# The silu half of a gated layer by Strassen's seven products in three of four token groups, with weight sums kept in HBM

**Profiler page.** The page is one execution under the profiler, slowest core; times in us unless marked ns, Lnnn a source line. Parts: engine busy times, 40 slices in busy tenths (PEclk is TensorE's granted clock), DMA queues, the critical chain, the costliest instruction groups (busy, mean ns, idle before and its releaser), DMA issues.

```text
span 5220.1 us, 62962 instructions; the slowest of 8 cores (5208.1 to 5220.1 us)
## 1 busy us (share of the span) xinstructions
PE 5125.5 (98%) x24240; PEld 2340.7 (45%) x24240; DVE 1342.1 (26%) x2114; ACT 1010.0 (19%) x1435; POOL 344.0 (7%) x426
## 2 busy tenths in 40 slices
PE   7989999999999999999999999999999999999999
PEld 3444444444444444444444444444444444444444
DVE  4372622222221023212211133113111232122113
ACT  2353421111100012111111022111111121111110
POOL 1040310000000011000000020000000110000002
PEclk9999999999999999999999999999999999999999
DMA  6061556999889544444444654444446454444445
GB/s 140 17 194 33 156 97 115 231 237 218 207 204 213 129 83 96 149 151 152 153 153 150 129 105 109 153 152 151 153 153 170 79 103 145 151 152 153 153 150 129
DMA packets 202187, 753.11 MB, mean 144 GB/s; under 512 B 23140, under 2 KB 25188, under 8 KB 192680
## 3 DMA queue, kind: packets, MB, share of 16 engines
q1 hardware_dynamic: 153792, 564.20, 33.8%
q0 software_dynamic: 42624, 176.41, 20.7%
q10 hardware_dynamic: 5480, 8.47, 0.5%
HBM read 766.00 MB, written 159.38 MB: 177 GB/s over the span
## 4 chain that ended last, share of the span: by engine, by line
PE 94%; DVE 2%; DMA 1%; issue 1%; ACT 0%; POOL 0%; DVEq 0%; ACTq 0%; SPq 0%; POOLq 0%
PE psb L593 44%; PE psb L558 17%; PE psb L533 8%; PE psb L526 8%; PE psb L631 7%; PE psb L311 2%; PE psb L344 2%; PE psb L331 2%; PE psb L606 1%; DMA wtk<-wkT 1%; DVE st L668 1%; PE psb L421 1%; DVE st L669 1%; DMA xp_hbm<-z 0%; DVE qf L742 0%
## 5 line engine op out<-in xcount | busy, mean ns | idle before, releaser
L593 PE MATMUL psb<-T,ring 128*128 128x512 bf16 x7680 | 1689.4, 379 | 0.0
L593 PEld LDWEIGHTS psb<-T,ring 128*128 128x128 bf16 x7680 | 751.5, 98 | 906.1
L533 PE MATMUL psb<-xnw,ring 128*128 128x512 bf16 x2048 | 485.4, 380 | 6.6 <-DVE Ra L931 6.6
L526 PE MATMUL psb<-xnw,ring 128*128 128x512 bf16 x2048 | 486.5, 381 | 2.5 <-ACT xT L1048 2.4
L558 PE MATMUL psb<-Ra,big 128*128 128x512 bf16 x1024 | 383.0, 379 | 0.0
L558 PE MATMUL psb<-Rc,big 128*128 128x512 bf16 x1024 | 383.0, 379 | 0.0
L558 PE MATMUL psb<-R,big 128*128 128x512 bf16 x1024 | 382.9, 379 | 0.0
L558 PE MATMUL psb<-Rb,big 128*128 128x512 bf16 x1024 | 382.9, 379 | 0.0
L1200 ACT ACTIVATE tmp<-psb 128x512 f32<-128x512 f32 x288 | 172.0, 597 | 1072.4 <-PE psb L593 1072.4
L921 DVE TENSOR_TENSOR ring<-big 128x2048 bf16<-128x2048 bf16 x160 | 188.1, 1221 | 631.7 <-DMA big<-h_t 448.6
L593 PE MATMUL psb<-Ra,ring 128*128 128x512 bf16 x1536 | 347.2, 379 | 0.0
(11 more groups left out here) (135 smaller groups left out, 3508.7 us busy)
## 6 DMA issues: line engine op xcount, KB each, us to landing
ring<-hs SPq DMA_DIRECT2D x672, 512.0 KB, 3.3
ring<-w_t POOLq DMA_DIRECT2D x184, 512.0 KB, 7.2
hs<-ring SPq DMA_DIRECT2D x160, 512.0 KB, 14.3
big<-h_t POOLq DMA_DIRECT2D x64, 1024.0 KB, 12.9
xr<-x SPq DMA_DIRECT2D x64, 512.0 KB, 7.0
hs<-big SPq DMA_DIRECT2D x64, 512.0 KB, 12.3
xp_hbm<-z SPq DMA_DIRECT2D x32, 512.0 KB, 7.6
xpr<-xp_hbm SPq DMA_DIRECT2D x32, 512.0 KB, 14.8
```

The source lines that it names most:

```text
L526: m = e.matmul(ps[p][:, :], b1[:, o:o + 128], xn_win(t, w, h, ic), start=(ic == 0), stop=(ic == NCH - 1))
L533: m = e.matmul(ps[p + 1][:, :], b2[:, o:o + 128], xn_win(t, w, h, ic), start=(ic == 0), stop=(ic == NCH - 1))
L593: m = e.matmul(ps[n % 8][:, :], wb[:, ic * 128:(ic + 1) * 128], src, start=(ic == 0 and pi < 5), stop=(ic == 15), skip_group_check=(pi >= 5))
```

**Old kernel.**

- time before, median of 2 runs: 5631.58 us (5455.28 to 5807.88)
- time of the profiled execution: 5221.65 us
- its span, slowest core: 5220.1 us (all cores: 5208.1 to 5220.1)
- mean granted TensorE clock: 0.994 to 0.996 of full speed
- PE busy: 98% of the span, 24240 matmuls
- DVE, ACT, POOL busy: 26%, 19%, 7%
- DMA: 144 GB/s mean
- chain that ended last: PE 94%; the gate (L526 and L533) 16%, hidden layers by products (L593) 44%, plain hidden layers (L558) 17%

**Task.**

```python
def _layernorm(x, axis=-1, eps=1e-5):
    m = jnp.mean(x, axis=axis, keepdims=True)
    v = jnp.var(x, axis=axis, keepdims=True)
    return (x - m) / jnp.sqrt(v + eps)
...
    def _L0_attn_ref(x, Wq, Wk, Wv, Wo, bo, Wf, bf):
        ...
        q = (x @ Wq).reshape(b, l, N_HEADS, HEAD_DIM)
        k = (x @ Wk).reshape(b, l, N_HEADS, HEAD_DIM)
        v = (x @ Wv).reshape(b, l, N_HEADS, HEAD_DIM)
        qf = jax.nn.relu(q @ Wf + bf)
        kf = jax.nn.relu(k @ Wf + bf)
        kv = jnp.einsum('blhf,blhd->bhfd', kf, v)
        out = jnp.einsum('blhf,bhfd->blhd', qf, kv)
        ...
        out = (out / normalizer).reshape(b, l, d)
        return out @ Wo + bo

    def _L0_ffn_ref(x, w1_w, w1_s, w2_w, w2_s, h1_w, h1_s, h2_w, h2_s, w3_w, w3_s):
        D_IN, D_HID = (1024, 4096)
        ...
        def _tlin(x, w, s):
            return jnp.einsum('bsi,oi->bso', x, w) * s
        h = jax.nn.silu(_tlin(x, w1_w, w1_s)) * _tlin(x, w2_w, w2_s)
        h = jax.nn.gelu(_tlin(h, h1_w, h1_s), approximate=False)
        h = jax.nn.gelu(_tlin(h, h2_w, h2_s), approximate=False)
        return _tlin(h, w3_w, w3_s)

    x = L0_attn_x            # 16 sequences of 2048 tokens, 1024 features
    x = x + _layernorm(_L0_attn_ref(_layernorm(x), ...))
    x = x + _layernorm(_L0_ffn_ref(_layernorm(x), ...))
```

**Patch.** In windows 1 to 3 the w1 half of the gate is computed by Strassen's seven products: for each of 16 blocks `q`, seven products of 4 matmuls give the four results (two blocks of 128 output features, two token halves) that took 4 x 8 matmuls. The w2 half stays plain (4 x 8 matmuls). ScalarE copies three products out of PSUM, DVE combines the seven into four tiles with six operations, ScalarE applies silu to them in place, and DVE multiplies them with w2's result. The five sums of w1 quadrants (and copies of two quadrants) are made by DVE in the gate of window 0, one block at a time, and stored by SyncE in a new HBM array `ws`; a ring slice of w1 in window 0 is now also held until its sums are made. Windows 1 to 3 load them in two slices for each block (2048 and 1536 columns), beside one slice of w2: 48 slices in place of 32. Five sums of the input's quadrants (`X`) are made by DVE ahead of the projection's evictions. The host lays out w1 and w2 in quadrants. The layernorm work of the window before and the sums `T` move to other places in the gate.

```diff
+    dr["ws"] = nc.dram_tensor("ws", [NQ, 128, NP * 512], BF16, kind="Internal")
...
+        ("X", [128, 4 * 2048], BF16, T0 + 160 * KB),
+        ("X4", [128, 2048], BF16, T0 + 44 * KB),
+        ("wsb", [128, 2 * NP * 512], BF16, T0 + 64 * KB),
...
+GATE_ORDER = ((3, 1, 0), (1, 0, 1), (2, 0, 0), (0, 1, 1))
+
+
+def w2_bank(m):
+    return 5 + m % 3
...
+    def gate_product(w, q, pi, wb):
+        n = (w - 1) * NQ + q
+        ti = (0, 1, -1, 2, -1, 3, 4)[pi]
+        if pi == 5:
+            e.wait_ge(S["gk"], 3 * n + 1)
+        elif pi == 6:
+            e.wait_ge(S["gk"], 3 * n + 2)
+        elif q == 0:
+            e.wait_ge(S["fs"], w * 16 - 7 + pi)
+        elif pi < 2:
+            e.wait_ge(S["gd"], 6 * n - 1 + pi)
+        if q == 0 and ti >= 0:
+            e.wait_ge(S["tx"], (w - 1) * 5 + ti + 1)
+        for ic in range(4):
+            if ti >= 0:
+                src = x_sum(t, ti).rearrange("p (s i tt) -> p s i tt", s=NSUB, tt=128)[:, :, ic, :]
+            elif pi == 2:
+                src = xn_win(t, w, 0, ic)
+            else:
+                src = xn_win(t, w, 1, 4 + ic)
+            m = e.matmul(ps[pi % 5][:, :], wb[:, (pi % 4) * 512 + ic * 128:(pi % 4) * 512 + (ic + 1) * 128],
+                         src, start=(ic == 0 and pi < 5), stop=(ic == 3), skip_group_check=(pi >= 5))
+        m.then_inc(S["gp"], 1)
+
+    def gate(w, k):
+        for q in range(NQ):
+            wb = ring_slot(k + 3 * q)
+            for pi in range(4):
+                gate_product(w, q, pi, wb)
+            wb = ring_slot(k + 3 * q + 1)
+            for pi in range(4, NP):
+                gate_product(w, q, pi, wb)
+            wb = ring_slot(k + 3 * q + 2)
+            for idx, (j, i, h) in enumerate(GATE_ORDER):
+                n = ((w - 1) * NQ + q) * 4 + idx
+                if q == 0 and idx < 3:
+                    e.wait_ge(S["fs"], w * 16 - 7 + w2_bank(n))
+                else:
+                    e.wait_ge(S["aw"], 62 + n)
+                for ic in range(NCH):
+                    o = quad_col(i, ic)
+                    m = e.matmul(ps[w2_bank(n)][:, :], wb[:, o:o + 128], xn_win(t, w, h, ic),
+                                 start=(ic == 0), stop=(ic == NCH - 1))
+                m.then_inc(S["w2m"], 1)
...
+    def slab_sums(q):
+        sem, need = slice_in(S, 2 * q)
+        e.wait_ge(sem, need)
+        if q >= 2:
+            e.wait_ge(S["dws%d" % (q % 2)], 16 * (q // 2))
+        slab = chunk(t["ring"], (2 * q) % NRING, 2048)
+        a11, a12, a21, a22 = (chunk(slab, i) for i in range(4))
+        dst = chunk(t["wsb"], q % 2, NP * 512)
+        for i, x0, x1, op in ((0, a11, a22, ALU.add), (2, a21, a22, ALU.add), (4, a11, a12, ALU.add),
+                              (5, a12, a22, ALU.subtract), (6, a21, a11, ALU.subtract)):
+            e.tensor_tensor(chunk(dst, i), x0, x1, op).then_inc(S["cs"], 1)
+        e.tensor_copy(chunk(dst, 1), a11).then_inc(S["cs"], 1)
+        e.tensor_copy(chunk(dst, 3), a22).then_inc(S["cs"], 1)
...
+            oc = oc_at(n)
+            if i == 2:
                 for j in range(NZ):
...
+            if i % 4 == 1:
...
+                slab_sums(i // 4)
...
+    def gate_combine(n):
+        pa, pb, pc, pe = ps[0][:, :], ps[1][:, :], ps[2][:, :], ps[4][:, :]
+        c22, c12, c11, c21 = (tmp_slot(t, 4 * n + j) for j in range(4))
+        e.wait_ge(S["gp"], 7 * n + 3)
+        e.wait_ge(S["gk"], 3 * n + 1)
+        e.tensor_tensor(c22, c22, pc, ALU.subtract).then_inc(S["gd"], 1)
+        e.wait_ge(S["gk"], 3 * n + 3)
+        e.tensor_tensor(c21, c11, pc, ALU.add).then_inc(S["gd"], 1)
+        e.wait_ge(S["gp"], 7 * n + 5)
+        e.wait_ge(S["gd"], 6 * n + 2)
+        e.tensor_tensor(c11, c11, pe, ALU.subtract).then_inc(S["gd"], 1)
+        e.tensor_tensor(c12, c12, pe, ALU.add).then_inc(S["gd"], 1)
+        e.wait_ge(S["gp"], 7 * n + 6)
+        e.wait_ge(S["gd"], 6 * n + 3)
+        e.tensor_tensor(c11, c11, pa, ALU.add).then_inc(S["gd"], 1)
+        e.wait_ge(S["gp"], 7 * n + 7)
+        e.tensor_tensor(c22, c22, pb, ALU.add).then_inc(S["gd"], 1)
+
+    def gate(w):
+        for q in range(NQ):
+            n = (w - 1) * NQ + q
+            gate_combine(n)
+            for idx, (j, i, h) in enumerate(GATE_ORDER):
+                oc = 16 * i + q
+                e.wait_ge(S["w2m"], w * 64 + 4 * q + idx + 1)
+                e.wait_ge(S["gsl"], 4 * n + idx + 1)
+                e.scalar_tensor_tensor(act_a(t, oc, h), ps[w2_bank(4 * n + idx)][:, :],
+                                       t["s2"][:, oc:oc + 1], tmp_slot(t, 4 * n + j),
+                                       ALU.mult, ALU.mult).then_inc(S["aw"], 1)
+            for gi in ((0, 1, 2), (3, 4, 5), (6, 7))[q] if q < 3 else ():
+                final_stats(w - 1, gi)
+            if q == 2:
                 final_var(w - 1)
-            if w > 0 and i == 11:
+            if q == 3:
                 final_shift(w - 1)
-            if w > 0 and i == 33:
-                for gi in range(8):
-                    e.wait_ge(S["dout%d" % gi], 16 * w)
-            if w > 0 and i >= 33 and h == 1:
-                e.wait_ge(S["aw"], w * 64 + i + 1)
+            if q >= 10:
+                if q == 10:
+                    for gi in range(8):
+                        e.wait_ge(S["dout%d" % gi], 16 * w)
+                e.wait_ge(S["aw"], w * 64 + 4 * q + 4)
+                c0, c1 = ((0, 3), (3, 6), (6, 9), (9, 12), (12, 14), (14, 16))[q - 10]
                 for ti in range(5):
-                    t_sum(ti, ("Ra", "Rb"), oc - 16, oc - 15)
+                    if q < 14 or ti != 2:
+                        t_sum(ti, ("Ra", "Rb"), c0, c1)
+        t_sum(2, ("Ra", "Rb"), 12, 16)
+
+    def x_sums(w):
+        e.wait_ge(S["dxw"], 32 * (w + 1))
+        quad = [[t["xnw1"][:, h * 4096:(h + 1) * 4096].rearrange("p (s c) -> p s c", s=NSUB)
+                 [:, :, a * 512:(a + 1) * 512] for h in range(2)] for a in range(2)]
+        (b11, b12), (b21, b22) = quad
+        for ti, x0, x1, op in ((0, b11, b22, ALU.add), (1, b12, b22, ALU.subtract),
+                               (2, b21, b11, ALU.subtract), (3, b21, b22, ALU.add),
+                               (4, b11, b12, ALU.add)):
+            e.tensor_tensor(x_sum(t, ti).rearrange("p (s c) -> p s c", s=NSUB), x0, x1, op
+                            ).then_inc(S["tx"], 1)
...
+        if w + 1 < NWIN:
+            x_sums(w + 1)
...
+    def gate_keep(n, j, pi, slot_free):
+        e.wait_ge(S["gp"], 7 * n + pi + 1)
+        if slot_free > 64:
+            e.wait_ge(S["aw"], slot_free)
+        e.activation(tmp_slot(t, 4 * n + j), ps[pi][:, :], AF.Copy, bias=0.0, scale=1.0
+                     ).then_inc(S["gk"], 1)
+
+    def gate(w):
+        if w > 1:
+            e.wait_ge(S["hg"], 128 * (w - 1))
+        for q in range(NQ):
+            n = (w - 1) * NQ + q
+            gate_keep(n, 0, 0, 64 + 4 * n - 7)
+            gate_keep(n, 1, 1, 64 + 4 * n)
+            gate_keep(n, 2, 3, 64 + 4 * n)
+            for idx, (j, i, h) in enumerate(GATE_ORDER):
+                oc = 16 * i + q
+                e.wait_ge(S["gd"], 6 * n + (2, 4, 5, 6)[idx])
+                e.activation(tmp_slot(t, 4 * n + j), tmp_slot(t, 4 * n + j), AF.Silu, bias=0.0,
+                             scale=t["s1"][:, oc:oc + 1]).then_inc(S["gsl"], 1)
+            if q >= 4 and q < 8:
+                final_apply(w - 1, 2 * (q - 4))
+                final_apply(w - 1, 2 * (q - 4) + 1)
...
+            if k - NRING < NW and (k - NRING) % 2 == 0:
+                e.wait_ge(S["cs"], 7 * ((k - NRING) // 2 + 1))
...
+            q, r = divmod(j, 3)
+            if r == 0:
+                load_part(k, dr["ws"][q][:, 0:2048], 2048)
+            elif r == 1:
+                load_part(k, dr["ws"][q][:, 2048:3584], 1536)
+            else:
+                load_slice(w, k, "w2_t", q)
...
+            for q in range(NQ):
+                e.wait_ge(S["cs"], 7 * (q + 1))
+                e.dma_start(out=dr["ws"][q], in_=chunk(t["wsb"], q % 2, NP * 512)
+                            ).then_inc(S["dws%d" % (q % 2)], 16)
...
+    def tile_quads(wT):
+        r = wT.reshape(2, 4, 128, 2, 16, 128).transpose(4, 2, 3, 0, 1, 5)
+        return asc(r.reshape(16, 128, 2048).astype(f32))
+
+    sh["w1_t"] = tile_quads(w1T)
+    sh["w2_t"] = tile_quads(w2T)
```

More of the change, by code:

```diff
@@ L27 @@
 NW = 32
+NWS = 48
+NTB = 29
 NP = 7
@@ L36 @@
     + ["dxp%d" % i for i in range(NZ)]
-    + ["dxn%d" % i for i in range(8)] + ["ds3"]
+    + ["dxn%d" % i for i in range(8)] + ["ds3", "dws0", "dws1"]
     + ["db%d" % i for i in range(NBIG)]
@@ L123, in build_program @@
         ("tmp", [128, 5 * 512], F32, 1536),
-        ("s3b", [128, 1024], F32, 1536),
+        ("s3b", [128, 1024], F32, T0 + 40 * KB),
         ("ring", [128, NRING * 2048], BF16, 1536 + 10 * KB),
@@ L229, in ring_base, with gate_slices, quad_col, x_sum @@
 def ring_base(w):
-    return 0 if w == 0 else NW + NW3 + (w - 1) * (NW + NH + NW3)
```

(152 more changed lines are left out.)

6 lines of the change are left out of this document (removed), and 3 rows, old and new, of the table SEM_NAMES.

**Forecast.** TensorE was taken to bound the kernel where the change acts. Terms -41 - 4 + 5 = -40 us of 5221.65, a factor 0.992, applied to the median of 5631.58, gave 5588 us, range 5190 to 5660.

**After the run.** Faster: a run takes 0.93% less time than it did.

| | before | after |
|---|---|---|
| timed runs (see below), us | 5218.85 to 5221.99 | 5170.13 to 5173.27 |
| ratio of these runs | | 0.9907, 95% interval 0.9894 to 0.992 |
| profiled execution, us | 5221.65 | 5174.65 |
| its span, slowest core | 5220.1 | 5173.1 |
| PE busy; matmuls | 98%; 24240 | 98%; 24048 |

The kernel became faster by 0.93%, about 48.5 us. The measured median after is 5173.21 us.

A forecast was written before the change was run, and what follows sets the result against it.

The forecast's parts named there:

- the level: Whole kernel: the factor 0.992, from -40 us of the profiled 5221.65, applied to the timed median of 5631.58 us, giving 5588.
- The main cause: Gates of windows 1 to 3: 64 matmuls fewer a window at 0.216 us, 13.8 us each, 41 us all on the path.
- 6.6 us of waits for DVE: Start of the three gates: banks come free two evictions at a time; about 1.5 us less wait each, 4 us in all.
- Added waits in the tight blocks of the gates: Blocks with layernorm statistics or `T` sums, where DVE has much work: 3 us of waits allowed in all.
- in window 0's gate for the attention layer's last stores: DVE's wait for the last attention stores, now at its third eviction, may delay TensorE: 2 us allowed.
- the fullest at 11 us of DVE work: Blocks with layernorm statistics or `T` sums: roughly 11 us of DVE work in a block of 60 matmuls (13 us).
- 66 were forecast: DVE in each Strassen gate: 96 combining operations at 0.687 us, 66 us on top of 88.71 in about 208 us.
- The way to be slower: DVE's in-order queue or the third ring slice delays all 48 blocks by over 4 us: 192 us, about 5790; slower by over 2%: 0.05.

**Why the forecast of the time was wrong, and where its parts were right.**

The kernel became 48.5 us faster, from 5220.6 to 5172.1 us. 41.4 us of it come from the 192 matmuls that are no longer done, 9.3 from pauses of TensorE that went with them by the new order of the layernorm work, and 2.5 us were given back at the end of the program. The forecast time was 5588 us, in a range from 5190 to 5660: the measured time lies below it, for the reason given under the level.

**The main cause: 64 fewer matmuls a gate, three times. Right, and shown.** The forecast took 192 matmuls at 0.216 us, 41 us, as the gain on the path. With 192 matmuls put back and all else kept, each gate went from 207.20 to 221.02 us, 41.4 us in three, and the time from about 5172 to 5214 us. TensorE paced a 128x512 matmul at 773.56 / 3584 = 0.2158 us ahead of and behind the change.
The Trainium skill, on the page TensorE: Matmul & The Clock Gate, section Back-to-back issue gap, gives N / 2.4 + 2.5 ns for a matmul alone at full clock, 215.8 ns for 512 columns, and this trace agrees to the digit. The same section holds that a stream of weight loads and matmuls at 512 columns comes down to about 131 ns each; here streams of 3584 such pairs took 215.8 ns each, and the measurement decides.

**A pause of 2.2 us in every old gate was given a wrong cause and too small a gain. Wrong.** The forecast saw 6.6 us of waits for DVE and put them at the gate's start, where banks come free two evictions at a time; it counted 4 us for them. The trace of before has the pause 59 us into the gate: POOL made the reciprocal roots of the layernorm only behind a weight load that waited 12.8 us for a ring slice, DVE stood 15.8 us for them in order, and its next multiplication freed a bank too late. The change moved both ends of this chain, which has nothing to do with seven products. The three gates lost 2.5, 4.2 and 2.5 us to it against the 221.02 us of 1024 matmuls at full pace: 9.3 us, of which 1.7 came from the lower granted clock behind one of the pauses (0.68 over 5.3 us). Shown both ways: in the old kernel the roots made two slices earlier took 8.7 us off the three gates with no Strassen product at all, and in the new kernel the roots made five slices later brought pauses of 2.5 us back and cost 9.8 us in the three gates. That the forecast had a gain here at all was luck: nothing at the gate's start made TensorE wait. The step that failed was to take a row of total waits and guess the place: a timeline of the few microseconds around the pause names it.
The Trainium skill, on the page Perfetto Trace Analysis, section Optimization Strategy, asks one to find the gaps of the limiting engine and then the semaphore that each waits on; followed one step further, from DVE to what DVE waited for, that gives the chain above.

**Added waits in the tight blocks of the gates, and in window 0's gate for the attention layer's last stores. Wrong in size.** The forecast allowed 3 us and 2 us. The kernel after has no wait of TensorE in any of the three gates and window 0's gate kept its length (230.0 us against 229.9). That DVE's work fits by block, not by share, was the right way to ask: a block of 60 matmuls is 12.95 us, and the forecast put the fullest at 11 us of DVE work; four blocks with `T` sums measured 10.9. Over a whole gate DVE's work grew by 52.9 us where 66 were forecast, for one thing because the `T` sums in the gate, now made for two or three feature blocks at a time, took 21.1 us by their durations where they had taken 29.0. With each multiplication of the gate done twice, 45 us more DVE work, a gate took only 7.2 us longer, and TensorE waited in the full blocks alone.

**The end of the program. Missed.** Behind the last matmul the kernel after takes 14.15 us where before took 11.68, with the same work on every engine. The old kernel with the moved roots also had the short end (66.9 us from the last projection's start, as before), and all kernels with the new gates the long one (69.4). The `DRAIN` at the end of POOL's queue makes the difference: it took 7.03 us on every core of the two kernels with the old gates and 10.96 us on every core of the four with the new ones, and there it ended last, 3.0 us after SyncE had come to its own behind the last store. Why it is longer stays open. POOL issues 48 more weight loads in the new kernels (232 into the ring in place of 184), but no run changes their number alone. It takes 2.5 us back.

The sum with the measured terms: -41.4 - 9.3 + 2.5 = -48.2 us, against 48.4 found from the first hidden layer to the end. The forecast had -40; of the 8 us between them 5.3 are the pauses and 5 the waits that did not come, less the 2.5 us at the end.

**The level. Wrong, and the cause of the missed range.** The change of -40 us was scaled to a median of 5631.58 us, which gave 5588 us, while the profiled execution stood at 5221.65. Its own level gives 5221.65 - 40 = 5182 us, 9 us from the measured 5173. The lower bound of 5190 us was then above even this. A span of a kernel bound by TensorE at a granted clock of 0.995 on all cores, which the profile showed, is the level to forecast from; two timed runs 234 and 586 us above it were no level.

**The way to be slower.** That DVE's queue or the third slice in the ring would delay each block by over 4 us did not come about: the blocks followed each other at 12.95 us, and no wait of TensorE for a slice of the ring stands in the trace.

**What to carry to other kernels.**

Before a saved matmul is priced, look at the one or two pauses of TensorE in the same stretch by a timeline and follow them through two engines: an in-order engine that waits for a small result of another, which stands behind a load in its queue, can be worth a fifth of the whole change and is mended by one number. Work added to an engine with room is free as long as it fits in every block that a bank or a buffer makes TensorE wait for; count it by block, with what else lands there. When timed runs lie far above a profiled execution at full clock on all cores, forecast from the profiled one.

**What was not expected of the hardware.**

- Groups of 4 matmuls that change bank each time (7 a block) ran at the same 0.2158 us a matmul as groups of 16: 28 took 6.04 us.
- One of three pauses of 2.2 us was followed by a mean granted clock of 0.68 for 5.3 us, the other two by none, and it was the pause in window 2 on all eight cores. With the roots made late in the new kernel it was the one in window 3, again on all eight.
- The same last work on the same engines ended 11.68 us after the last matmul in one program and 14.15 us in another, because the `DRAIN` of POOL's queue took 7.03 us in the first and 10.96 us in the second.
